# Order of the first loads, and spread FFN weight loads, in a linear-attention and FFN layer

**Trace summary.** One profiled execution on the slowest core, in us unless ns is written; L12 is line 12 of the kernel. 1 busy time (PEld: TensorE's weight loads), 2 busy tenths in 40 slices (PEclk: granted clock), 3 DMA queues, 4 the chain that ended last, 5 costly groups with the idle time before them and its releaser, 6 DMA issues.

```text
span 1365.5 us, 22336 instructions; the slowest of 8 cores (1360.6 to 1365.5 us)
## 1 busy us (share of the span) xinstructions
PE 1264.1 (93%) x9474; PEld 869.3 (64%) x9474; DVE 667.6 (49%) x1101; ACT 399.7 (29%) x698; POOL 254.5 (19%) x303
## 2 busy tenths in 40 slices
PE   0767999999989999999999999999999999999993
PEld 0556677777766666666666666666666666666661
DVE  0245576667652626345362644626264462635535
ACT  2543566656321212122121222222222221212211
POOL 2633454344210101010110101101010110101011
PEclk9988999999999999999999999999999999999997
DMA  9999632222340112020111101021010201201010
GB/s 157 208 194 215 156 103 92 94 93 86 78 124 1 37 65 70 16 70 16 70 55 48 70 16 70 16 70 69 32 70 16 70 31 71 70 17 70 1 62 31
DMA packets 30054, 99.09 MB, mean 73 GB/s; under 512 B 4099, under 2 KB 4100, under 8 KB 29956
## 3 DMA queue, kind: packets, MB, share of 16 engines
q1 hardware_dynamic: 23908, 75.64, 15.9%
q0 software_dynamic: 6048, 22.02, 10.3%
HBM read 90.31 MB, written 29.36 MB: 88 GB/s over the span
## 4 chain that ended last, share of the span: by engine, by line
PE 85%; DMA 6%; DVE 4%; ACT 2%; POOL 1%; issue 1%; SPq 0%; POOLq 0%; DVEq 0%
PE pb L360 84%; DMA XB<-x_tok 6%; PE pb L367 1%; ACT XN L377 1%; DVE AC L723 1%; DVE YB L589 1%; DVE QF L479 1%; DVE K L527 1%; DVE AT L541 1%; POOL XN L431 1%; ACT E L377 0%; SPq L390 0%; DVE SBD L583 0%; POOL stats L428 0%; POOL QG L515 0%
## 5 line engine op out<-in xcount | busy, mean ns | idle before, releaser
L360 PE MATMUL pb<-XRF,fc_sb 128*128 128x256 bf16 x4096 | 527.5, 273 | 0.0
L360 PE MATMUL pb<-pj_sb,H 128*128 128x512 bf16 x2048 | 525.4, 379 | 0.6
L360 PEld LDWEIGHTS pb<-XRF,fc_sb 128*128 128x128 bf16 x4096 | 401.3, 98 | 149.3
L690 DVE TENSOR_TENSOR H<-RL,pb 128x512 bf16<-128x512 bf16 x256 | 175.3, 685 | 421.0 <-ACT RL L377 421.0
L377 ACT ACTIVATE RL<-pb 128x512 bf16<-128x512 f32 x256 | 152.9, 597 | 640.4 <-PE pb L360 640.4
L360 PEld LDWEIGHTS pb<-pj_sb,H 128*128 128x128 bf16 x2048 | 199.4, 98 | 146.1 <-issue 3.9
L740 POOL TENSOR_TENSOR OT<-OT,XO 128x512 f32<-128x512 f32 x64 | 93.6, 1483 | 875.7 <-DVE OT L737 875.7
L723 DVE SCALAR_TENSOR_TENSOR AC<-YS,AC 128x1024 bf16<-128x1024 f32 x128 | 170.3, 1346 | 0.0
L360 PE MATMUL pb<-XR,wk_sb 128*128 128x256 bf16 x512 | 68.5, 283 | 13.3 <-DVE DN L559 7.7
L360 PE MATMUL pb<-wo_sb,YBF 128*128 128x512 bf16 x256 | 64.6, 387 | 14.7 <-DVE OT L737 14.7
L360 PE MATMUL pb<-XR,wq_sb 128*128 128x256 bf16 x512 | 69.4, 285 | 1.6 <-DVE XR L440 1.0
(11 more groups left out here) (71 smaller groups left out, 869.2 us busy)
## 6 DMA issues: line engine op xcount, KB each, us to landing
XB<-x_tok SPq DMA_DIRECT2D x32, 512.0 KB, 4.3
XO<-x_tok SPq DMA_DIRECT2D x32, 512.0 KB, 4.9
out<-OT SPq DMA_DIRECT2D x32, 512.0 KB, 3.2
fc_sb<-fc POOLq DMA_DIRECT2D x16, 512.0 KB, 27.2
xr_s<-XR SPq DMA_DIRECT2D x16, 512.0 KB, 3.5
pj_sb<-pj POOLq DMA_DIRECT2D x16, 512.0 KB, 63.3
XRF<-xr_s SPq DMA_DIRECT2D x16, 512.0 KB, 3.2
yb_s<-YB SPq DMA_DIRECT2D x16, 256.0 KB, 2.1
```

Of the source, the lines that this page charges most:

```text
L360: last = e.matmul(o, l, rh, start=st, stop=sp, tile_position=tp)
L690: vop(t_dve_psum(FH), lambda e: e.tensor_tensor(out=h2[:], in0=rl[:], in1=bank[b][:], op=ALU.mult), [rl.at(), bankr(b)], [h2.at()])
```

**Old kernel.**

| stretch, us | length | PE busy | POOL busy | granted PE clock | DMA share | GB/s |
|---|---|---|---|---|---|---|
| 0 to 20 | 20 | 0.00 | 4.75 | 1.00 | 0.84 | 119 |
| 20 to 40 | 20 | 3.00 | 7.54 | 1.00 | 1.03 | 206 |
| 80 to 100 | 20 | 11.54 | 7.57 | 0.82 | 1.03 | 205 |
| 120 to 140 | 20 | 13.73 | 6.50 | 0.84 | 1.04 | 216 |
| 180 to 200 | 20 | 18.65 | 8.81 | 1.00 | 0.27 | 94 |
| 430 to 600 | 170 | 169.95 | 16.92 | 1.00 | 0.14 | 48 |

**Reference program.**

```python
xn = layernorm(x)                         # 8 x 4096 x 1024
q, k = elu(xn @ W_Q.T) + 1, elu(xn @ W_K.T) + 1      # 8 heads of 64
v = xn @ W_V.T
S, z = gamma * S + k v^T, gamma * z + k   # step by step over the tokens
y = (q S) / (q . z + 1e-6) * sigmoid(xn @ W_g.T + b_g)
s = y @ W_O.T
h = relu(xn @ W_fc.T) ** 2                # 4096 wide
m = h @ W_proj.T                          # then 5 spike steps on m: count / 5
out = x + s * silu(spikes(m))
```

**Change tried.** The first four chunks of x get buffers of their own, and chunks 0 and 1 are issued at the head of SyncE's queue; the first query weights wait for them, and chunks 2 and 3 wait for the first query weights. Eight constant transfers become three, on ScalarE's queue. The FFN weights are no longer queued together after stage 0: from stage 1 on, two pieces are issued per stage, each after the stage's value projection. Twelve instead of eight tiles of `pj` are loaded at the end of the attention phase.

```diff
+    def part(self, lo, hi):
+        return Buf(self.t[:, lo:hi], self.space, self.base + lo * self.esz, self.esz, hi - lo)
...
-    a_pj = [pj.base + 24 * D * 2, pj.base + 32 * D * 2]
+    a_pj = [pj.base + 20 * D * 2, pj.base + 32 * D * 2]
...
+    cb = sb("cb_sb", 4 * P, BF16)
+    cf = sb("cf_sb", 5, F32)
+    cr = sb("cr_sb", P + H, F32, parts=1)
+    identb, tsc, zmask, r1t = [cb.part(k * P, (k + 1) * P) for k in range(4)]
...
-    XB = [sb(f"XB{i}", D, F32, a_wo) for i in range(2)]
+    XB = [sb(f"XB{i}", D, F32, a_wo if i < 2 else a_pj) for i in range(4)]
...
-        dma("SP", dst[:], src, f"c{k}", [], [dst.at()], 32768)
...
+    for k, (dst, src) in enumerate([(cr, cr_d), (cf, cf_d), (cb, cb_d)]):
+        dma("ACT", dst[:], src, f"c{k}", [], [dst.at()], 32768)
+
+    def wload(buf, src, lo, hi, key, after=()):
+        o = dma("POOL", buf[:, lo:hi], src[:, lo:hi], key, [], [buf.at(lo, hi)],
+                (hi - lo) * P * 4, cast=True)
+        o.deps.update(after)
+        return o
...
+    def xload(c, after=()):
+        xb = XB[c % 4]
+        o = dma("SP", xb[:], x_d[c], f"xb{c % 4}", [dreg("x", c)], [xb.at()], P * D * 4)
+        o.deps.update(after)
+        return o
...
-        dma("SP", xb[:], x_d[c], f"xb{c % 2}", [dreg("x", c)], [xb.at()], P * D * 4)
+        if c >= 2 * ST:
+            xload(c)
...
+    gate = [xload(c) for c in range(ST)]
+    for buf, src, nm in ((wq, wq_d, "wq"), (wk, wk_d, "wk"), (wv, wv_d, "wv"), (wg, wg_d, "wg")):
+        for i in range(2):
+            o = wload(buf, src, i * 2048, (i + 1) * 2048, f"{nm}{i}",
+                      [gate[i]] if nm == "wq" else [])
+            if nm == "wq" and i == 0:
+                for c in range(ST, min(nch, 2 * ST)):
+                    xload(c, [o])
...
-    def wload_big(ft0, ft1):
-        for j in range(ft0, ft1, 2):
-            wload(fc, fc_d, j * 1024, (j + 2) * 1024, f"fc{j}")
+    pieces = [(fc, fc_d, j * D, f"fc{j}") for j in range(0, NFT, 2)]
+    pieces += [(pj, pj_d, j * D, f"pj{j}") for j in range(0, 20, 2)]
+    per = -(-len(pieces) // max(1, nst - 2))
...
-        proj(s)
-        if s == 0:
-            wload_big(0, NFT)
-            for j in range(0, 24, 2):
-                wload(pj, pj_d, j * D, (j + 2) * D, f"pj{j}")
+        mark = proj(s)
+        if s > 0 or nst == 1:
+            for _ in range(per):
+                if pieces:
+                    buf, src, lo, key = pieces.pop(0)
+                    wload(buf, src, lo, lo + 2 * D, key, [mark])
...
-    for j in range(24, NFT, 2):
+    for j in range(20, NFT, 2):
```

More of the change, by code:

```diff
@@ L253, in build_program @@
     pj_d = din("pj", [P, 32 * D], F32)
[L254 to L261, removed]
+    cb_d = din("cb", [P, 4 * P], BF16)
+    cf_d = din("cf", [P, 5], F32)
+    cr_d = din("cr", [1, P + H], F32)
     out_d = nc.dram_tensor("out", [nch, P, D], F32, kind="ExternalOutput").ap()
@@ L289, in build_program @@
     wo = sb("wo_sb", 4 * D, BF16)
-    a_pj = [pj.base + 24 * D * 2, pj.base + 32 * D * 2]
+    a_pj = [pj.base + 20 * D * 2, pj.base + 32 * D * 2]
     a_wo = [wo.base, wo.base + 4 * D * 2]
     a_q = [wq.base, wo.base]
-    identb = sb("identb_sb", P, BF16)
+    cb = sb("cb_sb", 4 * P, BF16)
+    cf = sb("cf_sb", 5, F32)
+    cr = sb("cr_sb", P + H, F32, parts=1)
+    identb, tsc, zmask, r1t = [cb.part(k * P, (k + 1) * P) for k in range(4)]
+    bgh, r127 = cf.part(0, 4), cf.part(4, 5)
+    onesr, dls = cr.part(0, P), cr.part(P, P + H)
     DMASK = sb("DMASK", H * P, BF16)
     GQF = sb("GQF", FH, BF16)
[L297 to L303, removed]
     dla = sb("dla", H, F32, parts=1)
@@ L394, in dreg @@
         return ("D" + name, i, i + 1, 0, P)
-    for k, (dst, src) in enumerate([(identb, identb_d), (tsc, tsc_d), (zmask, zmask_d),
-                                    (r1t, r1_d), (r127, r127_d), (onesr, onesr_d),
-                                    (bgh, bg_d), (dls, dl_d)]):
-        dma("SP", dst[:], src, f"c{k}", [], [dst.at()], 32768)
[L403 to L409, removed]
+    for k, (dst, src) in enumerate([(cr, cr_d), (cf, cf_d), (cb, cb_d)]):
[10 more added lines that the diff above has]
+        return o
     def ln(c):
-        xb, xn, st = XB[c % 2], XN[c % 2], stats[c % 2]
+        xb, xn, st = XB[c % 4], XN[c % 2], stats[c % 2]
         s, cc = c // ST, c % ST
         xr = XR[s % 2]
-        dma("SP", xb[:], x_d[c], f"xb{c % 2}", [dreg("x", c)], [xb.at()], P * D * 4)
+        if c >= 2 * ST:
+            xload(c)
         act(t_act(D) + 0.19, xn[:], xb[:], AF.Identity, [xb.at()], [xn.at(), st.at(0, 1)],
@@ L492, in proj @@
             b3 = bank[b][:].rearrange("p (h w) -> p h w", w=DKH)
-            act(t_act(FH), v3, b3, AF.Copy, [bankr(b)], [v65.at()])
+            mark = act(t_act(FH), v3, b3, AF.Copy, [bankr(b)], [v65.at()])
         for half in range(2):
@@ L501, in proj @@
                     scale=0.5, bias=bgh[:, ft:ft + 1])
+        return mark
     def attn(c):
@@ L660, in build_program @@
             attn(s * ST + cc)
+    for buf, src, lo, key in pieces:
+        wload(buf, src, lo, lo + 2 * D, key)
     for i in range(2):
         wload(wo, wo_d, i * 2048, (i + 1) * 2048, f"wo{i}")
-    for j in range(24, NFT, 2):
+    for j in range(20, NFT, 2):
         wload(pj, pj_d, j * D, (j + 2) * D, f"pj{j}")
@@ L777, in _prep_host @@
         "pj": by_row(inputs["L0_ffn_W_proj"]),
[L778 to L787, removed]
+        "cb": np.concatenate([np.eye(P), np.maximum(tt[None, :] - tt[:, None], 0),
+                              tt[None, :] >= tt[:, None],
+                              np.broadcast_to(tt[None, :] + 1, (P, P))],
+                             axis=1).astype(ml_dtypes.bfloat16),
+        "cf": np.concatenate([np.asarray(inputs["L0_attn_W_g_b"], np.float32).reshape(4, P).T,
+                              (127 - tt)[:, None].astype(np.float32)], axis=1),
+        "cr": np.concatenate([np.ones((1, P), np.float32),
+                              np.asarray(inputs["L0_attn_decay_log"], np.float32)
+                              .reshape(1, H)], axis=1),
     }
```

**Forecast.** The prediction took DMA to bound the first 160 us and TensorE the FFN phase; 30 us behind the queue plus 23 us of earlier start, less 15 us, gave 38 us off 1368.8: 1330 us, 80% range 1315 to 1345.

**After the run.** The edit saved 2.4% of the run time.

The changed kernel takes 1335.77 us (median of 5 runs), the kernel before 1367.93 us beside it: 32.2 us less. The ratio is 0.9763, 95% interval 0.9744 to 0.9782. These two medians leave nothing out, but a few runs of either kernel, in which one die was held at a lower clock, lie far above the rest; the ratios, and the gains further down, are of the other runs.

A forecast was written before the change was run, and what follows sets the result against it.

The forecast's parts named there:

- 30 us lost behind the queue of weights: First to last query projection: 332 us before, 302 us at the steady pace, so 30 us lost behind queued weight transfers.
- 23 us of an earlier start: Start of the kernel: with x first, the first query projection comes 23 us earlier than its 39.6 us.
- 12 us for the first two stages: Deduction from the gain: 8 us for the first stage's late attention weights, 4 us for late x in the next.
- 3 us for the issues: Deduction for GpSimd issuing spread weight transfers between layer norm and attention: 0.2 us a stage, 3 us in all.
- The first projection near 16 us: Start of the kernel: layer norm begins near 6 us, the first projection near 16 us, once the first query weights have landed.
- a phase without hindrance: Query projections at the steady pace: 15 x 19.82 us plus about 4.3 us for the last stage's matmuls, 302 us.
- the floor that the forecast named: First stage: the last gate weights land near 40 us, where an unhindered first stage would be done at 36.
- The rival named in the forecast: Spread transfers and issues stretch each of 13 stages by 2 us, leaving 1357 us; chance of within 2%: 0.16.
- DMA sets the pace, not TensorE: First 160 us: DMA sets the pace; waits for x cost 24.61 us at first and still 13.12 us at 83 us.

**Why the prediction was right, and which terms were not.**

The main cause of the gain is that the FFN weight transfers are no longer issued together. With that part alone put into the kernel before, the time fell from 1368.94 to 1337.52 us, 31.4 of the 32.2 us that the whole change brought (1367.93 to 1335.77).

**The forecast, 38 us to 1330 us, was near in its sum and not in its terms.** It summed 30 us lost behind the queue of weights and 23 us of an earlier start, less 12 us for the first two stages and 3 us for the issues: 23 us from the start, and 15 from the stretch behind it. Measured by the first and last query projection (39.6 and 371.2 us before, 33.9 and 339.1 us after), the start gave 5.7 us, and the stretch behind it shrank by 331.6 - 305.2 = 26.4 us.

**"The first projection near 16 us" failed.** The first query projection came at 33.9 us. Only the query weights had been made to wait for x, so GpSimd issued five other weight transfers ahead of the first of them and six ahead of the second; the first query weights were issued at 7.21 us and the chain waited 26.59 us for them.

**"12 us for the first stages and 3 us for the issues" belong to that early start.** With the late one little had to be taken off: the 305.2 us are only 3.6 us above the 301.6 that the forecast reckoned for a phase without hindrance, and a stage with two transfers in it takes 19.83 us, against 19.82 before, so the 0.2 us a stage that were priced for the issues did not come. With the query weights' wait for x taken away, the forecast's sum comes out in both its parts: the first query projection began at 17.3 us and the last at 334.0, so the start gave 22.3 us (forecast 23) and the stretch 331.6 - 316.7 = 14.9 (forecast 15, though all of it fell on the first stages, which were priced at 12), and the kernel took 1331.52 us. So the forecast fits a kernel that loads the query weights first, which the changed one does not. What holds both times together is the floor that the forecast named, the last attention weights "near 40 us": they landed at 41.4 us in the changed kernel and at 44.5 with the early start, which so brought only 4 to 5 us.

**The early x brought next to nothing here.** The spread alone left 302.6 us from the first to the last query projection, so it gave back nearly all of the 30 us lost behind the queue. Early x, the four buffers and the merged constants add 0.8 us to it by difference, which is within the noise; they were not tried one by one. The rival named in the forecast, that the transfers stretch each stage by 2 us, did not come.

**"DMA sets the pace, not TensorE", read from waits for x, was about half of the cause.** In the kernel before, ScalarE idled 50.7 us for x in the first 160 us, and 2.2 us after. But with the 28 early transfers left in their places at an eighth of their size (the rest spread), the gain was 15.8 us, not 31.4. The other 15 us or so, by difference and with an eighth of the bytes still in place, are tied to the issues themselves. GpSimd issues up to 12 of them in a row, 6.37 us, between the small operations of layer norm, and the scheduler, which counts 1.0 us for each, orders the other engines' work around that gap; with the small transfers, layer norm's second pass on ScalarE for the third stage came at 69.61 us, some 9 us after GpSimd had its numbers ready. The wait for x is what the chain shows, and the prediction took it for the whole.

**The parts of the change overlap.** All of it but the spread, with the 26 transfers issued together, gave 17.9 us (1351.03 us); the spread alone gave 31.4, and both together 32.2. In the changed kernel x is loaded two chunks further ahead, in four buffers, and the queue's traffic stays hidden: with the same 26 transfers at an eighth of the size the gain was 18.3 us, no better. There the about 15 us that issuing them together costs come from the row of issues and the order, not from the bytes. The same full transfers, told to yield to layer norm and attention in the schedule, took 1339.48 us, with the DMA engines at 1.02 of their share from 60 to 160 us and ScalarE idle for x for 2.4 us.

**TensorE's clock was lower, too.** From 60 to 160 us, first in the kernel before and then in the changed one (us, length, busy us of PE, PEld, DVE, ACT, POOL with counts, granted PE clock, DMA share, GB/s):

```profile
60.00:160.00 100.00, 78.72 (x730) 59.63 (x728) 52.12 (x130) 49.22 (x93) 41.66 (x64) 0.86 0.99 202
...
60.00:160.00 100.00, 94.41 (x1003) 74.93 (x1002) 68.49 (x176) 62.33 (x116) 51.12 (x75) 1.00 0.59 150
```

Where TensorE was busy for 78.72 of the 100 us, with waits in between, the granted clock was 0.86 of the 2.4 GHz level; where it was busy for 94.41 us, it was 1.00. How the lost time divides between idling and the lower level wasn't tried.

Left open: the two ways in which a row of issues costs time, GpSimd being busy and the order planned around it, were not run apart. In the trace of the changed kernel with its 26 transfers issued together, GpSimd had layer norm's numbers ready near 63.5 us and the second pass on ScalarE came at 73.18 us, behind operations that waited for TensorE, which speaks for the order. A scheduler that counts an issue at its measured 0.53 us was not run either.

**What to carry to other kernels.**

A wait that a profile puts down to DMA may have two causes, the bytes in the queue and the instructions that put them there; shrinking the transfers while leaving the issues in place goes far to tell them apart in one run. Where a scheduler fixes the order of all engines, weights that are needed late should be given the last claim on the issuing engine, or be spread over the stages. And a wait added to one transfer hands its place in the queue to all that don't have it: give the wait to those that should come later.

**What the runs showed of the hardware.**

An issue of a casting DMA took GpSimd the same time for 2048 columns and for 256. Twelve in a row took 6.37 us (0.53 us each) in the kernel before, with 2048 columns a piece,

```profile
56.94 6.37 POOL L390 DMA_DIRECT2D pj_sb<-pj  x12
```

and 6.37 us with 256 columns. The Trainium skill, "Perfetto Trace Analysis", section "DMA Instruction — SWDGE (GPSIMD)", says that what the profiler shows of such an instruction is the writing of its descriptors and not the movement of data; the two equal rows agree.

A load of x is not held up by the whole backlog of weights. The 28 weight transfers that the kernel before queued between 27 and 63 us are about 94 us of the engines' time (an estimate, 28 times 3.36 us). Yet x took a median of 12.5 us to land between 60 and 160 us there, against 3.7 us in the changed kernel:

```profile
XB<-x_tok SPq DMA_DIRECT2D x9, 512.0 KB, 12.5
...
XB<-x_tok SPq DMA_DIRECT2D x11, 512.0 KB, 3.7
```

The Trainium skill, "DMA: Bandwidth & Descriptors", section "Queues, rings and completion order", says that each DMA engine takes turns between the queues that have work for it. The trace agrees: x, on SyncE's queue, gets through between the weights on GpSimd's. It fits that loading further ahead was enough to hide it: with all 26 transfers queued in the changed kernel, x took medians of 17.8 us (issued in a row) and 16.9 us (issued in the gaps that layer norm and attention leave GpSimd), less than the 19.83 us of a stage, and ScalarE idled only 1.8 and 2.4 us for it.
